# Folding two biases into weight rows, one feature path for keys and queries, and a batch-0-first order in a two-MoE attention block

**Profiler page.** One profiled execution on the slowest core, in us unless ns is written; L12 is line 12 of the kernel. 1 busy time (PEld: TensorE's weight loads), 2 busy tenths in 40 slices (PEclk: granted clock), 3 DMA queues, 4 the chain that ended last, 5 costly groups with the idle time before them and its releaser, 6 DMA issues.

```text
span 510.3 us, 8053 instructions
## 1 busy us (share of the span) xinstructions
PE 462.1 (91%) x2673; PEld 368.5 (72%) x2673; DVE 247.1 (48%) x706; ACT 211.2 (41%) x488; POOL 209.2 (41%) x314
## 2 busy tenths in 40 slices
...
DMA packets 54367, 46.71 MB, mean 92 GB/s; under 512 B 4739, under 2 KB 47796, under 8 KB 53686
## 3 DMA queue, kind: packets, MB, share of 16 engines
...
...
## 4 chain that ended last, share of the span: by engine, by line
PE 59%; POOL 11%; DVE 10%; issue 8%; SPq 5%; DMA 3%; ACT 2%; DVEq 0%; POOLq 0%; ACTq 0%
PE psA L627 15%; PE psB L646 14%; PE psC L758 5%; PE psB L707 5%; POOL sorted L1304 5%; POOL got L1319 4%; PE psA L553 4%; PE psA L688 3%; PE psA L555 3%; PE psA L554 3%; DVE qm L1214 2%; PE psA L749 2%; POOL rstd L1254 1%; PE psC L581 1%; PE psC L603 1%
## 5 line engine op out<-in xcount | busy, mean ns | idle before, releaser
L827 ACT ACTIVATE R<-psA,cols 128x256 f32<-128x256 f32 x192 | 75.2, 476 | 80.8 <-PE psA L627 80.8
L646 PEld LDWEIGHTS psB<-W,R 128*128 128x128 f32 x768 | 93.8, 193 | 6.9 <-ACT R L827 3.2
L646 PE MATMUL psB<-W,R 128*128 128x128 f32 x768 | 94.5, 276 | 3.1 <-ACT R L827 2.4
L1319 POOL DMA_INDIRECT got<-sorted,slots x48 | 46.5, 969 | 90.6 <-DMA sorted<-ysb 75.8
L627 PE MATMUL psA<-xTd,W 128*128 128x256 f32 x256 | 66.7, 408 | 0.0
L1253 POOL TENSOR_SCALAR ve<-mv 128x4 f32<-128x4 f32 (+1 forms) x23 | 8.6, 373 | 127.0 <-DVE mv L925 126.5
L627 PEld LDWEIGHTS psA<-xTd,W 128*128 128x128 f32 x256 | 50.2, 206 | 6.7
L827 ACT ACTIVATE R<-psA,b1o 128x256 f32<-128x256 f32 x88 | 34.5, 475 | 31.6 <-PE psA L627 31.6
L1099 DVE TENSOR_TENSOR ysb<-psB,b2r 128x256 f32<-128x256 f32 x22 | 9.3, 425 | 72.8 <-PE psB L646 72.8
L646 PEld LDWEIGHTS psB<-wr,R 128*128 128x128 f32 x352 | 42.7, 192 | 1.1
L646 PE MATMUL psB<-wr,R 128*128 128x128 f32 x352 | 42.8, 275 | 0.0
...
## 6 DMA issues: line engine op xcount, KB each, us to landing
...
got<-sorted,slots POOLq DMA_INDIRECT x48, 2.5
```

The source lines that it names most:

```text
L646: last = nc.tensor.matmul(bank(g)[:, t * P:(t + 1) * P], hid[:, g % 2, c * ROWS + t * P:c * ROWS + (t + 1) * P], w[:, c, :], start=(c == 0 ...
L827: last = nc.scalar.activation(hid[:, g % 2, cs], ps(st)[:, cs], ACT.Gelu, bias=bias)
L1319: nc.gpsimd.indirect_dma_start(out=got[:, c % 2, k, t, :], out_offset=None, in_=xs[:, :], in_offset=bass.IndirectOffsetOnAxis(ap=slots[:, ...
```

**Timings so far.**

| | before |
|---|---|
| time, median of 3 runs | 514.95 us (514.43 to 515.1) |
| the profiled execution's own time | 512.07 us |
| its span | 510.3 us |
| TensorE (PE) busy, matmuls | 462.1 us (91%), 2673 |
| TensorE weight load (PEld) busy | 368.5 us (72%) |
| VectorE (DVE) busy | 247.1 us (48%) |
| ScalarE (ACT) busy | 211.2 us (41%) |
| GpSimd (POOL) busy | 209.2 us (41%) |
| chain that ended last | PE 59%, POOL 11%, DVE 10%, issue 8%, SPq 5%, DMA 3%, ACT 2% |

**Task.**

```python
def moe(x):                                  # 8 experts, hidden width 512, top 2 of 8
    logits = (x @ gate_w + gate_b) / 0.9
    p = softmax(where(top2(logits), logits, -inf))
    h = gelu(einsum('bsd,edf->bsef', x, w1) + b1)
    y = einsum('bsef,efd->bsed', h, w2) + b2
    return layernorm(einsum('bse,bsed->bsd', p, y)) * ln_g + ln_b

def attention(x):
    q = elu(einsum('nsf,fhd->nshd', x, wq) + bq) + 1
    k = elu(einsum('nsf,fhd->nshd', x, wk) + bk) + 1
    v = einsum('nsf,fhd->nshd', x, wv) + bv
    kv = einsum('nshd,nshm->nhmd', k, v)
    z = 1 / (einsum('nlhd,nhd->nlh', q, k.sum(1)) + 1e-6)
    return einsum('nlhm,hmf->nlf', einsum('nlhd,nhmd,nlh->nlhm', q, kv, z), wo) + bo

x = x + 0.5 * moe(layernorm(x))
x = x + attention(layernorm(x))
x = x + 0.5 * moe(layernorm(x))
```

**Patch.** The tokens that enter K and Q are normalised without a gain, so a token's 128 features sum to zero, and feature 0 is minus the sum of the others. The change subtracts row 0 of the weights of queries and keys from all their rows, which leaves row 0 free, and writes (bias + 1) / 16 there; feature 0 of the transposed tokens is set to 16, exactly, in the high part, and 0 in the low part. K and Q then come out of the same three matmuls with bias and the added 1, and the two-row bias matmul goes. Q takes the path of K after that: one exponential over 1024 columns on ScalarE, and one VectorE instruction that reads PSUM, in place of two exponentials and two ReLUs of 512 columns on ScalarE and a VectorE instruction on SBUF. The weight split on GpSimd gets two more instructions per weight, and row 0 of each weight is loaded once more as a broadcast to 128 partitions. The order of the steps is a new list: the first units of batch 0 come ahead of the statistics of the other batches, the loads of x for batches 2 and 3 and of the gate's weights change places with expert weights, and the five zero fills of the sorted buffer are mixed with the last expert loads.

```diff
--- before
+++ after
 ORDER = """
-stats.0.0.0.2 stats.0.0.2.4 stats.0.1.0.4 marks norm.0.0.0.2 norm.0.0.2.4 tr.0.0.0.2.C norm.0.1.0.4 tr.0.0.2.4.C
-tr.0.1.0.4.C lg.0.0.C lg.0.1.C glog.0.0 rank.0.0 stats.0.2.0.4 stats.0.3.0.4 probs.0.0 bias.A norm.0.2.0.4
-norm.0.3.0.4 glog.0.1 up.0.0 up.0.1 down.0.0 up.0.2 consts down.0.1 tr.0.2.0.4.C tr.0.3.0.4.C lg.0.2.C glog.0.2
-lg.0.3.C glog.0.3 rank.0.1 up.0.3 down.0.2 up.0.4 down.0.3 up.0.5 pos.0.1.C ldx.0.0 probs.0.1 down.0.4 sc.0.1 up.0.6
-down.0.5 up.0.7 down.0.6 up.0.8 down.0.7 up.0.9 down.0.8 up.0.10 down.0.9 up.0.11 sc.0.2 down.0.10 ldx.0.1 up.0.12
-bkrow down.0.11 ldx.0.2 ldx.0.3 ldx.0.4 up.0.13 down.0.12 plan.0.C up.0.14 down.0.13 tin.0.0.C up.0.15 down.0.14
-tin.0.1.C up.0.16 down.0.15 st.0.0 ldx.0.5 regs.0.8 tin.0.2.C up.0.17 gain down.0.16 tin.0.3.C up.0.18 down.0.17
-st.0.1 sc.0.3 tin.0.4.C up.0.19 ldx.0.6 regs.0.9 st.0.2 ldx.0.7 regs.0.10 st.0.3 ldx.0.8 regs.0.11 st.0.4 down.0.18
...
+stats.0.0.0.2 stats.0.0.2.4 norm.0.0.0.2 bias.A norm.0.0.2.4 tr.0.0.0.2.C tr.0.0.2.4.C lg.0.0.C glog.0.0 rank.0.0
+probs.0.0 stats.0.1.0.4 stats.0.2.0.4 norm.0.1.0.4 up.0.0 up.0.1 down.0.0 up.0.2 down.0.1 up.0.3 stats.0.3.0.4
+tr.0.1.0.4.C norm.0.2.0.4 norm.0.3.0.4 ldx.0.0 down.0.2 ldx.0.1 up.0.4 down.0.3 up.0.5 ldx.0.2 tr.0.2.0.4.C ldx.0.3
+marks lg.0.1.C glog.0.1 down.0.4 tr.0.3.0.4.C lg.0.2.C lg.0.3.C up.0.6 glog.0.2 glog.0.3 rank.0.1 pos.0.1.C ldx.0.4
+probs.0.1 down.0.5 up.0.7 sc.0.1 plan.0.C down.0.6 up.0.8 down.0.7 up.0.9 down.0.8 up.0.10 down.0.9 sc.0.2 sc.0.3
+up.0.11 down.0.10 up.0.12 down.0.11 gain xsh.0.0 up.0.13 down.0.12 up.0.14 down.0.13 wsplit.0 tin.0.0.C up.0.15
+down.0.14 tin.0.1.C up.0.16 st.0.0 ostats.0.0.0.2 down.0.15 tin.0.2.C up.0.17 down.0.16 tin.0.3.C ldx.0.5 regs.0.8
+up.0.18 down.0.17 tin.0.4.C up.0.19 st.0.1 ldx.0.6 regs.0.9 down.0.18 st.0.2 tin.0.5.C ldx.0.7 regs.0.10 st.0.3
...
         kcol = sb("kcol", [P, HP])
         ksum = sb("ksum", [P, HP * 32])
         low_rows = sb("low_rows", [P, 1])
-        bkr = sb("bkr", [2, 2 * BANK], F32R)
-        ones2 = sb("ones2", [2, P], F32R)
-        less2 = sb("less2", [2, 1])
+        row_keep = sb("row_keep", [P, 1])
+        row_add = sb("row_add", [P, 1])
+        row_max = sb("row_max", [P, 1])
 
...
             return max(g for g in GROUPS if g[0] == r and g[1] <= n)
-        bk2 = km[0:2, 0, :]
-        bkh = km[0:2, 1, :].bitcast(F32R)
         stage = X
...
             if kind in ("K", "Q"):
-                done, n = (feature_ready if kind == "K" else X_ready), feature_use[st] + 1
+                done, n = feature_ready, feature_use[st] + 1
             elif kind in ("bvwo", "wvT", "VW"):
                 done, n = fold_read, {"bvwo": 1, "wvT": 2, "VW": 3}[kind] + place[st]
             else:
...
             sp.dma_start(x[:, 0:2, :], x_v[:, 0:2, :]).then_inc(x_loaded[0], 16)
             sp.dma_start(x[:, 2:4, :], x_v[:, 2:4, :]).then_inc(x_loaded[NB], 16)
-            sp.dma_start(gw[:, :], gate_w).then_inc(small_loaded, 16)
-            sp.dma_start(gb[:, :], gate_b.partition_broadcast(P)).then_inc(small_loaded, 16)
             load_expert(1)
             sp.dma_start(b2all[:, :, :].rearrange("p e d -> p (e d)"),
                          b2.rearrange("e d -> (e d)").partition_broadcast(P)).then_inc(b2_loaded, 16)
+            sp.dma_start(gw[:, :], gate_w).then_inc(small_loaded, 16)
+            sp.dma_start(gb[:, :], gate_b.partition_broadcast(P)).then_inc(small_loaded, 16)
             sp.dma_start(x[:, ST:2 * ST, :], x_v[:, ST:2 * ST, :]).then_inc(x_loaded[1], 16)
             load_expert(2)
+            sp.dma_start(x[:, 2 * ST:3 * ST, :], x_v[:, 2 * ST:3 * ST, :]).then_inc(x_loaded[2], 16)
             load_expert(3)
-            sp.dma_start(x[:, 2 * ST:3 * ST, :], x_v[:, 2 * ST:3 * ST, :]).then_inc(x_loaded[2], 16)
+            sp.dma_start(x[:, 3 * ST:, :], x_v[:, 3 * ST:, :]).then_inc(x_loaded[3], 16)
             load_expert(4)
-            load_expert(5)
-            sp.dma_start(x[:, 3 * ST:, :], x_v[:, 3 * ST:, :]).then_inc(x_loaded[3], 16)
-            load_expert(6)
-            load_expert(7)
-            sp.dma_start(gain[:, :], ln_g.partition_broadcast(P)).then_inc(ln_loaded, 16)
-            sp.dma_start(shift[:, :], ln_b.partition_broadcast(P)).then_inc(ln_loaded, 16)
             sp.wait_ge(zeros_ready, 1)
             per = SORTED_ROWS // P
             fill_v = xs.rearrange("(p i) d -> p (i d)", i=per)
             zeros = qm[:, :, :].rearrange("p c n -> p (c n)")
-            for a, b in ((0, 24), (24, 48), (48, 72), (72, 96), (96, per)):
+
+            def fill(a, b):
+
                 sp.dma_start(fill_v[:, a * P:b * P], zeros[:, 0:(b - a) * P]).then_inc(filled, 16)
-            for u in range(2):
+
+            fill(0, 24)
+            load_expert(5)
+            sp.dma_start(gain[:, :], ln_g.partition_broadcast(P)).then_inc(ln_loaded, 16)
+            sp.dma_start(shift[:, :], ln_b.partition_broadcast(P)).then_inc(ln_loaded, 16)
+            fill(24, 48)
+            load_expert(6)
+            fill(48, 72)
+            load_expert(7)
+            fill(72, 96)
+            fill(96, per)
+            for u, b in enumerate((bq, bk)):
                 sp.dma_start(stage[:, u, :], att_w[u]).then_inc(aw_loaded[u], 16)
+                sp.dma_start(row0[u], att_w[u][0, :].partition_broadcast(P)).then_inc(aw_loaded[u], 16)
+                sp.dma_start(km[0:1, u, :], b.rearrange("h m -> (h m)").rearrange("(a n) -> a n", a=1)).then_inc(aw_loaded[u], 16)
             sp.dma_start(wo_sb[:, :, :], wo.rearrange("(c j) m d -> (j m) c d", j=2)).then_inc(wo_loaded, 16)
-            for u in range(2):
-                sp.dma_start(bk2[u:u + 1, :], bk.rearrange("h m -> (h m)").rearrange("(a n) -> a n", a=1)).then_inc(bk_loaded, 16)
             for st in steps:
                 kind, a = st[0], st[1:]
...
@@ -680,12 +686,10 @@
                     if i == 0:
                         pe.wait_ge(ax_ready, n + 1)
                         pe.wait_ge(aw_ready, 2)
-                        pe.wait_ge(bkr_ready, 1)
                     ts_ = slice(i * P, (i + 1) * P)
                     for j in range(2):
                         cs = slice(j * BANK, (j + 1) * BANK)
-                        split3(ps(st)[:, cs], xh[:, n % 2, ts_], xl[:, n % 2, ts_], Ah[:, 1, cs], Al[:, 1, cs], True, False)
-                        last = nc.tensor.matmul(ps(st)[:, cs], ones2[:, :], bkr[:, cs], start=False, stop=True)
+                        last = split3(ps(st)[:, cs], xh[:, n % 2, ts_], xl[:, n % 2, ts_], Ah[:, 1, cs], Al[:, 1, cs], True, True)
                     last.then_inc(full["A"], 1)
                 elif kind == "Q":
 
...
-            act.dma_start(rows[32:40, :], bq.rearrange("(c j) m -> c (j m)", j=2)).then_inc(rows_loaded, 16)
-            act.dma_start(rows[40:48, :], bv.rearrange("(c j) m -> c (j m)", j=2)).then_inc(rows_loaded, 16)
-            act.dma_start(rows[48:49, :], bo.rearrange("(a d) -> a d", a=1)).then_inc(rows_loaded, 16)
+            act.dma_start(rows[32:40, :], bv.rearrange("(c j) m -> c (j m)", j=2)).then_inc(rows_loaded, 16)
+            act.dma_start(rows[40:41, :], bo.rearrange("(a d) -> a d", a=1)).then_inc(rows_loaded, 16)
             for st in steps:
                 kind, a = st[0], st[1:]
                 if kind == "bias":
                     wait_full(act, st)
...
-                    if r == FFN2 and k == 0:
-                        act.wait_ge(feature_ready, len(feature_use))
                     if e is None:
                         act.wait_ge(plan_ready, half_of(r) + 1)
...
                         act.wait_ge(full["A"], max(ring_use[s2][1] for s2 in feature_use if s2[1] == n - 2) + 1)
                     wait_full(act, st)
-                    nc.scalar.copy(xh[:, n % 2, :], ps(st)[:, 0:TOK]).then_inc(axh_ready, 1)
-                elif kind == "K":
-                    n, i = a
+                    if n == 0:
+                        act.wait_ge(aw_ready, 2)
+                    nc.scalar.activation(xh[:, n % 2, :], ps(st)[:, 0:TOK], ACT.Identity, bias=row_add[:, :], scale=row_keep[:, :])\
+                        .then_inc(axh_ready, 1)
+                elif kind in ("K", "Q"):
+
                     k = feature_use[st]
                     wait_full(act, st)
                     if k == 0:
@@ -853,19 +857,6 @@
                     if k >= 2:
                         act.wait_ge(feature_ready, k - 1)
                     nc.scalar.activation(X[:, fslot(k), :], ps(st), ACT.Exp, bias=less1[:, :]).then_inc(X_ready, 1)
-                elif kind == "Q":
-                    n, j = a
-                    k = feature_use[st]
-                    wait_full(act, st)
-                    act.wait_ge(feature_ready, k - 1)
-                    if n == 0:
-                        act.wait_ge(b_full, PER_FFN)
-                    for q in range(2):
-                        cs = slice(q * BANK, (q + 1) * BANK)
```

(63 more changed lines are left out.)

32 lines of the change are left out of this document (19 added, 13 removed).

**Predicted.** The prediction took TensorE to bound the kernel, busy for 462.1 of the 510.3 us span. From 515 us it took 4 us at the start and 11 us in attention, giving 500 us, range 490 to 509.

**Effect.** Change in run time: -4.2%.

The changed kernel took 492.81 us (median of 4 runs, 491.07 to 495.36) against 514.69 us before (4 runs, 513.6 to 515.1): a ratio of 0.9582, 95% interval 0.9536 to 0.9628, so 21.9 us faster.

What follows compares the result with a forecast made beforehand.

Steps and rivals of the forecast that it cites:

- The bias matmuls as the larger term: In attention, 32 two-row bias matmuls take 15.8 us of TensorE and all go; 11 us of that arrive.
- the loss on the way: In attention, the part of the two-row matmuls' 15.8 us not expected to arrive; 11 us were expected to.
- comparison of the rows with those of a full 128-row term: In attention, the two-row bias matmuls' 15.8 us were said to be as much as a full 128-row term.
- VectorE and GpSimd would hold back part of it: In attention, VectorE has little spare and GpSimd's gathers set when batches 1 to 3 begin; 11 of 15.8 us arrive.
- ScalarE's saving in the query path is off the path: In attention, ScalarE is busy under 15 of 25 us, so its shorter query work was counted as no gain.
- The order as a matter of the start alone: The new order was priced only at the start, 3 to 4 us, with no gain counted for it in attention.
- The start, 3 to 4 us: Before the first normalised tokens' transposes, the new order drops VectorE's wait for batch 1's load, saving 3 to 4 us.
- the wait for sorted rows: TensorE's 4.8 us wait ending the scatter chain may move earlier with the loads of x; nothing more counted.
- GpSimd's longer split of the weights: GpSimd's extra subtraction per weight was said to fall under dense units; no cost was counted in the sum.

**Why the forecast held in direction and range, and which of its steps failed.**

The main cause of the 21.9 us is the removal of the 32 two-row bias matmuls of K. Put back into the changed kernel with nothing else undone, they raised the time from 492.8 to 507.7 us and attention from 178.3 to 192.2 us; taken out of the kernel before alone, they lowered it by 2.6%, about 13 us.

**The bias matmuls as the larger term: right; their size: too small.** The forecast priced them at 15.8 us, from their row, and let 11 us arrive. Their price is 0.63 us each, 20 us in all, by the distance from one group of matmuls to the next: 1.32 us with a two-row matmul, 0.69 us without. Of the 20 us, 11.5 us arrived in attention when the matmuls alone were taken out of the kernel before (193.7 to 182.2 us), and 13.9 us were lost when they were put back into the changed kernel. So the 11 us came near by luck: the price was some 4 us too low, and the loss on the way, 4.8 us in the forecast and 8.5 us in the kernel before, about as much too small. The row of a matmul leaves out what it does to its neighbours: the two-row weight load started only with its own matmul, and the next load of 128 rows waited as well. With a fourth matmul on all 128 partitions a group took 0.93 us, 0.24 us more than three matmuls, and attention 178.9 us. The forecast's comparison of the rows with those of a full 128-row term also misled. Even the rows differ (15.8 us against 12.8 us), and matmuls overlap: a 128-row term whose row shows 0.39 us costs 0.24 us.

**VectorE and GpSimd would hold back part of it: right for VectorE, not shown for GpSimd.** TensorE's busy time in attention fell by 21.6 us and its idle time rose by 6.2 us, to 23.8 us; 17.3 us of that are waits for VectorE and 1.0 us for GpSimd. Whether the gathers on GpSimd hold attention back through VectorE was not tried.

**ScalarE's saving in the query path is off the path: wrong in the changed kernel.** The forecast judged it by ScalarE being busy under 15 of 25 us. With the old query path in the changed kernel the time was 504.2 us and attention 9.0 us longer. ScalarE then runs four instructions of 0.7 us a step nearly without a gap inside a batch's queries, 11 us for the four steps of the first batch (four exponentials of 1.1 us in the changed kernel), and VectorE's query instruction waits for it for 15.8 us over attention instead of 6.1 us. A share over 25 us, in which K, Q and output stages alternate, does not show such a stretch. On TensorE 2.8 of the 9.0 us are idle time, and 6.2 us are matmuls that take longer, at a granted clock of 0.91 instead of 0.94. That the query path costs the 9.0 us in this list is shown; by which of its steps stays open.

**The order as a matter of the start alone: wrong.** The forecast counted nothing for the new list in attention. The new code in the old list, with six steps moved a little ahead, took 511.8 us, with attention at 194.1 us: a query's PSUM buffer stays taken until VectorE has read it, and in the old list VectorE comes to it late. TensorE's waits for VectorE's query instruction in attention come to 10.9 us there, against 0.3 us in the changed kernel; at the longest, 2.4 us, VectorE starts 5.0 us after ScalarE's exponential, behind an output step of the batch before and the ranking of experts. Without two-row matmuls attention took 182.2 us with the old list and old path, 187.3 us with the new list and old path, 194.1 us with the old list and new path, and 178.3 us with both new. So path and list are one change, together 3.9 us, and neither has a price of its own. Of the 11.9 us between old and new path in the old list, 4.1 us are idle time of TensorE and 7.8 us matmuls that take longer, at a granted clock of 0.91 instead of 0.95, so the late buffers account for a part. Whether the six moved steps add to the 194.1 us was not tried.

**The start, 3 to 4 us: right in kind, 2.5 us at attention.** VectorE's wait for batch 1's load was the cause at the first dense unit: with these statistics put back first in the changed kernel, that unit came 4.4 us later and the first K matmul 5.2 us later. Against the kernel before, the first dense unit comes 7.3 us earlier but the first K matmul only 2.5 us, since the new list does the other batches' transposes behind more dense units: the last logits that the scatters need start at 36.4 us instead of 33.3 us, and the scatters on GpSimd start at 46.4 instead of 47.3 us. They end at 76.7 instead of 79.1 us, so more of the 2.5 us comes from the scatters taking 30.3 instead of 31.8 us than from their earlier start; in the old list two instructions for the gain and shift of the normalisation stand between them, and in the new list behind them. This was not tried by itself. The forecast counted nothing for the wait for sorted rows, and it stayed, 4.3 us instead of 4.8 us. GpSimd's longer split of the weights, forecast under dense units, ran at 78.9 to 86.0 us and at 144.5 to 151.5 us, the second under the sorted blocks, both ahead of attention.

**The sum.** 4 and 11 us were forecast; 2.5 and 15.4 us were measured in the two profiled executions, and 0.9 us in the second layer. Of the 4.4 us by which attention exceeds its term, 3.9 us belong to the query path and the list in attention, which the forecast put at nothing. The medians lie 3 us farther apart than those executions, about the spread of single runs (491 to 495 us after). So the direction came from the right main cause, and the time fell into the range although the main term was mis-sized and two other steps missed.
